# A two-layer transformer step on eight cores: less descriptor room, more context and reciprocal buffers, later products, transposes in quarters

**Profiler page.** One profiled execution on the slowest core, in us unless ns is written; L12 is line 12 of the kernel. 1 busy time (PEld: TensorE's weight loads), 2 busy tenths in 40 slices (PEclk: granted clock), 3 DMA queues, 4 the chain that ended last, 5 costly groups with the idle time before them and its releaser, 6 DMA issues.

```text
span 2030.2 us, 29599 instructions; the slowest of 8 cores (2007.1 to 2030.2 us)
## 1 busy us (share of the span) xinstructions
PE 1908.2 (94%) x9069; PEld 870.6 (43%) x9252; DVE 1037.9 (51%) x1641; ACT 935.2 (46%) x1260; POOL 419.0 (21%) x526
## 2 busy tenths in 40 slices
PE   6997988999999799989999999999999999899996
PEld 2443443444444344434444444444444444344442
DVE  0323773778798787334454444444444445443332
ACT  1333543656677563134445554545455545532221
POOL 1233332222322112011121122111211221210000
PEclk9998998999999999999999999999999999999998
DMA  9798769847853836563223223323222232853342
GB/s 149 128 156 139 158 145 172 142 104 150 155 95 63 107 91 184 107 141 56 56 49 61 53 53 63 57 54 53 51 60 54 52 63 51 168 143 148 146 164 86
DMA packets 126937, 209.33 MB, mean 103 GB/s; under 512 B 80576, under 2 KB 80576, under 8 KB 118464
## 3 DMA queue, kind: packets, MB, share of 16 engines
q0 software_dynamic: 24192, 88.09, 26.9%
q1 hardware_dynamic: 102592, 119.33, 22.8%
HBM read 227.57 MB, written 42.21 MB: 133 GB/s over the span
## 4 chain that ended last, share of the span: by engine, by line
PE 80%; DMA 10%; issue 3%; DVE 3%; POOL 2%; ACT 1%; SPq 1%; another core or an unknown queue 0%; DVEq 0%; ACTq 0%; POOLq 0%
PE pj L699 60%; PE s_ps L712 9%; PE c_ps L725 9%; DMA rr_res<-recip 3%; DMA rb<-rr_res 3%; DMA xw<-xT 2%; DMA xb_res<-z 1%; PE misc L761 1%; DVE acc L944 1%; DMA ws<-wq 1%; PE misc L745 1%; DVE z L1009 0%; POOL ctx L1102 0%; POOL small L1109 0%; DVE acc L923 0%
## 5 line engine op out<-in xcount | busy, mean ns | idle before, releaser
L839 ACT ACTIVATE pt<-s_ps,mbias 128x1024 bf16<-128x1024 f32 (+1 forms) x608 | 621.0, 1026 | 430.3 <-PE s_ps L712 408.5
L699 PE MATMUL pj<-x2T,ws 128*128 128x512 bf16 x3008 | 711.3, 381 | 10.6 <-DVE ws L1028 5.7
L699 PEld LDWEIGHTS pj<-x2T,ws 128*128 128x128 bf16 x3072 | 293.4, 98 | 345.8 <-issue 17.8
L725 PE MATMUL c_ps<-pt,v 128*128 128x512 bf16 (+3 forms) x1171 | 329.2, 360 | 25.9 <-POOL pt L1080 19.1
L699 PE MATMUL pj<-xw,ws 128*128 128x512 bf16 x1126 | 283.3, 392 | 35.7 <-DMA xw<-xT 19.8
L944 DVE TENSOR_TENSOR acc<-acc,pt 128x1024 f32<-128x1024 f32 x216 | 270.9, 1254 | 29.5 <-ACT pt L839 21.1
L699 PE MATMUL pj<-wo,ctx 128*128 128x512 bf16 x1001 | 248.2, 384 | 4.0 <-POOL ctx L1102 1.9
L699 PE MATMUL pj<-wp,ctx 128*128 128x512 bf16 x1003 | 223.8, 382 | 5.6 <-POOL ctx L1102 4.7
L1102 POOL TENSOR_TENSOR ctx<-cf,rb 128x512 bf16<-128x512 f32 x128 | 171.8, 1343 | 156.5 <-DMA rb<-rr_res 155.9
L899 DVE RECIPROCAL recip<-misc 16x32 f32<-16x32 f32 x128 | 44.0, 344 | 306.7 <-PE misc L761 291.7
L699 PEld LDWEIGHTS pj<-xw,ws 128*128 128x128 bf16 x1152 | 111.5, 100 | 168.6 <-issue 53.6
(11 more groups left out here) (68 smaller groups left out, 1033.4 us busy)
## 6 DMA issues: line engine op xcount, KB each, us to landing
rb<-rr_res SPq DMA_DIRECT2D x128, 256.0 KB, 4.1
ws<-wq POOLq DMA_DIRECT2D x56, 512.0 KB, 9.2
z<-x SPq DMA_DIRECT2D x16, 1024.0 KB, 6.6
x_res<-z SPq DMA_DIRECT2D x16, 1024.0 KB, 4.9
ws<-wqk POOLq DMA_DIRECT2D x32, 512.0 KB, 5.7
z<-x_res SPq DMA_DIRECT2D x16, 1024.0 KB, 4.9
out<-z SPq DMA_DIRECT2D x16, 1024.0 KB, 3.9
xw<-xT POOLq DMA_DIRECT2D x16, 512.0 KB, 14.9
```

Source lines behind the costliest of these rows:

```text
L699: ins = t.matmul(pj[gi % 2][:, :], lhs, rhs, start=(c == 0), stop=(c == NCH - 1))
L725: ins = t.matmul(c_ps[:, q0:q0 + n], vb[:, c * 128:(c + 1) * 128], pt[g % N_PT][:, o:o + n], start=(st.first and m == 0), stop=(st.last an ...
L839: s.activation(pt[g % N_PT][:, 0:o + n], s_ps[g % 2][:, 0:o + n], AF.Exp, bias=mbias[sid % 4][:, :]).then_inc(exp_done, 1)
```

**Old kernel.**

| what | before |
|---|---|
| median of three executions | 2043.41 us (2031.74 to 2079.46) |
| the profiled execution, time | 2031.69 us |
| its span on the slowest core (core 6) | 2030.2 us; cores 2007.1 to 2030.2 us |
| busy: TensorE matmul, VectorE, ScalarE, GpSimd | 1908.2, 1037.9, 935.2, 419.0 us |
| chain that ended last, by engine | PE 80%, DMA 10%, issue 3%, DVE 3%, POOL 2%, ACT 1%, SPq 1% |
| longest waits of TensorE by releaser | DMA xw<-xT 19.8 us, POOL mask L1080 19.1 us, DMA ws<-wq 14.9 us, DVE mhat L891 11.4 us, POOL ctx L1102 6.6 us |
| landing of a V transpose (128 x 512) | 2.5 us median of 68 |
| data moved | 209.33 MB, mean 103 GB/s |

**Task.**

```python
def attn(x, Wqkv_w, Wqkv_b, out_w, out_b):      # 16 query heads, one shared K and V head of 128
    qkv = einsum('bsd,ed->bse', x, Wqkv_w) + Wqkv_b
    scores = einsum('bqhd,bkd->bhqk', q, k) / sqrt(128)
    attn = softmax(where(causal, scores, min_val))
    ctx = einsum('bhqk,bkd->bqhd', attn, v).reshape(B, S, D_MODEL)
    return einsum('bsd,ed->bse', ctx, out_w) + out_b

def ffn(x, Wa, Wp, w_std, w_rec):               # a second attention, 16 heads with K and V of their own
    fused = x @ (Wa * col_scale[None, :])
    ...
    Qf = concatenate([Q_std, q_tail]); Kf = concatenate([K_std, k_tail])
    attn = softmax(where(causal, Qf @ Kf.T / sqrt(128), min))
    return (attn @ V).transpose(0, 2, 1, 3).reshape(B, T, C) @ Wp

x = layernorm(x + attn(x, ...))                 # x: (8, 2048, 2048) f32
x = layernorm(x + ffn(x, ...))
```

**Patch.** The region kept for software DMA descriptors is set to 8192 bytes (the default was used before; the constants began at 16928), and everything behind it moves down. In the room gained lie two more context buffers and two more reciprocal buffers; the 16 x 32 `recip` tiles go from two to four, with a semaphore each. The norm of most blocks stands 26 us behind the start of its row sum's tick in place of 16, and its reload 8 us behind in place of 6. Each `turn` is cut into four transposes of 512 columns, 3.5 us (later 2.25 us) apart on the list, in place of one per 14 us (9 us). One weight load, the four parts of each last weight matrix and one `blend` are placed on other ticks. Small constant tiles are packed together.

```diff
-CONST0 = 16928
-A0 = 19424
+SCRATCH = 8192
+CONST0 = SCRATCH + 544
+A0 = CONST0 + 2496
...
-N_CF = 4
-N_RB = 2
+N_CF = 6
+N_RB = 4
+N_REC = 4
...
-CF_BUF = [n % 8 if n < 16 else n % 4 for n in range(NB)]
+CF_BUF = [n % (N_CF + 4) if n < 16 else (n - 16) % N_CF for n in range(NB)]
...
-    do(max(_i + 1, at_time(start(_i) + (6.0 if _n < 56 else 3.5))), ("rb", _n))
-    NORM_TICK[_n] = at_time(start(_i) + (16.0 if _n < 56 else 11.0))
+    _late = _n < 56 and _n % 16 < 13
+    do(max(_i + 1, at_time(start(_i) + (8.0 if _late else 6.0 if _n < 56 else 3.5))), ("rb", _n))
+    _at = at_time(start(_i) + (26.0 if _late else 16.0 if _n < 56 else 11.0))
+    NORM_TICK[_n] = max(_at, NORM_TICK[_n - 1] if _n else 0)
...
-            do(MID0 + 11, ("weights", _l))
+            do(MID0 + 8, ("weights", _l))
...
-    _free = _t + (14.0 if _j < 8 else 9.0)
-    do(at_time(_t), ("turn", _j))
+    _gap = 3.5 if _j < 8 else 2.25
+    _free = _t + 4 * _gap
+    for _q in range(4):
+        do(at_time(_t + _gap * _q), ("turn", _j, _q))
...
-        do(GROUP_TICK[("v", H - 1, _e)] + 1, ("wp", _e, _i))
+        do(GROUP_TICK[("v", H - 1, _e)] + 1 + _i, ("wp", _e, _i))
...
-        do(HEAD_TICK[0] - 1, ("blend", 1))
+        do(HEAD_TICK[0] - 4, ("blend", 1))
...
-    nc = bass.Bass("TRN2", target_bir_lowering=False)
+    nc = bass.Bass("TRN2", target_bir_lowering=False, dynamic_dma_scratch_size=SCRATCH)
...
-    cf = [row(f"cf{i}", 30720 + 2048 * i, 512, F32) for i in range(N_CF)]
+    cf = [row(f"cf{i}", 30720 + 2048 * i if i < 4 else 62464 + 2048 * (i - 4), 512, F32) for i in range(N_CF)]
...
-    rb = [row(f"rb{i}", 38912 + 2048 * i, 512, F32) for i in range(N_RB)]
+    rb = [row(f"rb{i}", 38912 + 2048 * i if i < 2 else 66560 + 2048 * (i - 2), 512, F32) for i in range(N_RB)]
...
-        rec_out = [sem(f"rec_out{i}") for i in range(2)]
+        rec_out = [sem(f"rec_out{i}") for i in range(N_REC)]
...
-                        if i >= 2:
-                            seen.wait_ge(rec_out[i % 2], 16 * (i // 2))
-                        v.reciprocal(recip[i % 2][:, :], misc[0:16, 0:32]).then_inc(misc_out, 1)
+                        if i >= N_REC:
+                            seen.wait_ge(rec_out[i % N_REC], 16 * (i // N_REC))
+                        v.reciprocal(recip[i % N_REC][:, :], misc[0:16, 0:32]).then_inc(misc_out, 1)
...
-                    dst = x2T[w][:, :].rearrange("p (c s) -> p c s", c=NCH)[:, :, j % 4 * 128:(j % 4 + 1) * 128]
-                    y.dma_start(dst, xb_d[j * 128:(j + 1) * 128, :].rearrange("p (c f) -> p c f", c=NCH),
+                    dst = x2T[w][:, q * 2048:(q + 1) * 2048].rearrange("p (c s) -> p c s", c=4)
+                    dst = dst[:, :, j % 4 * 128:(j % 4 + 1) * 128]
+                    src = xb_d[j * 128:(j + 1) * 128, q * 512:(q + 1) * 512]
+                    y.dma_start(dst, src.rearrange("p (c f) -> p c f", c=4),
                                 transpose=True).then_inc(turned[j % 4], 16)
```

More of the change, by code:

```diff
@@ L529, in build_program @@
     rsum = [const(f"rsum{i}", [128, 32], F32) for i in range(2)]
-    recip = [const(f"recip{i}", [16, 32], F32) for i in range(2)]
+    recip = [const(f"recip{i}", [16, 32], F32) for i in range(N_REC)]
     mhat = [const(f"mhat{i}", [128, 1], BF16) for i in range(2)]
-    mbias = [const(f"mbias{i}", [128, 1], F32) for i in range(4)]
+    mbias_all = const("mbias", [128, 4], F32)
+    mbias = [mbias_all[:, i:i + 1] for i in range(4)]
     small = [const(f"small{i}", [128, 8], F32) for i in range(2)]
-    zsum4 = [const(f"zs4_{i}", [128, 4], F32) for i in range(4)]
-    zsq4 = [const(f"zq4_{i}", [128, 4], F32) for i in range(4)]
+    zsum_all = const("zs4", [128, 16], F32)
+    zsq_all = const("zq4", [128, 16], F32)
+    zsum4 = [zsum_all[:, 4 * i:4 * i + 4] for i in range(4)]
+    zsq4 = [zsq_all[:, 4 * i:4 * i + 4] for i in range(4)]
     mhalf = const("mhalf", [128, 1], F32)
@@ L684, in unit @@
                                 for i in range(4):
-                                    seen.wait_ge(turned[i], 16 * (group[2] + 1))
+                                    seen.wait_ge(turned[i], 64 * (group[2] + 1))
                     if kind in ("K", "V", "Q"):
@@ L1190, in store_sums @@
                     y.dma_start(rr_d[n, :].rearrange("(b j) -> b j", b=16),
-                                recip[n % 2][:, :]).then_inc(rec_out[n % 2], 16)
+                                recip[n % N_REC][:, :]).then_inc(rec_out[n % N_REC], 16)
                 def load_sums(n):
-                    seen.wait_ge(rec_out[n % 2], 16 * (n // 2 + 1))
+                    seen.wait_ge(rec_out[n % N_REC], 16 * (n // N_REC + 1))
                     if n >= N_RB:
@@ L1241, in store, with turn @@
                                 z[b][:, :]).then_inc(z_out[b], 16)
-                def turn(j):
+                def turn(j, q):
                     w = j // 4
@@ L1247, in turn @@
                     if j >= 4:
-                        seen.wait_ge(turned[j % 4], 16 * w)
-                    dst = x2T[w][:, :].rearrange("p (c s) -> p c s", c=NCH)[:, :, j % 4 * 128:(j % 4 + 1) * 128]
-                    y.dma_start(dst, xb_d[j * 128:(j + 1) * 128, :].rearrange("p (c f) -> p c f", c=NCH),
+                        seen.wait_ge(turned[j % 4], 64 * w)
+                    dst = x2T[w][:, q * 2048:(q + 1) * 2048].rearrange("p (c s) -> p c s", c=4)
+                    dst = dst[:, :, j % 4 * 128:(j % 4 + 1) * 128]
+                    src = xb_d[j * 128:(j + 1) * 128, q * 512:(q + 1) * 512]
+                    y.dma_start(dst, src.rearrange("p (c f) -> p c f", c=4),
                                 transpose=True).then_inc(turned[j % 4], 16)
@@ L1268, in _ @@
                         elif what[0] == "turn":
-                            turn(what[1])
+                            turn(what[1], what[2])
                         elif what[0] == "bo":
```

**Predicted.** TensorE, busy for 94% of the span, was taken to bound the kernel. Stalls 17 us plus clock 8 us less 4 us of costs made 21 us: 2043 - 21 = 2022 us, range 1995 to 2045.

**Outcome.** Change in run time: -0.6%.

The kernel after takes 2018.1 us (median of 12 executions) beside 2037.58 us for the kernel before (12 executions, three of them those of the table above). The ratio is 0.994, with a 95% interval of 0.9913 to 0.9967: 12 us faster, 7 to 18 us by the interval. Some executions of both kernels (up to 2362.29 us) ran with a lower clock on one die; ratios and means of several executions here leave them out, the medians of 2018.1 and 2037.58 us don't.

A forecast was written before the change was run, and what follows sets the result against it.

The forecast's parts named there:

- within 2%: Forecast case that the time stays within 2% of the kernel before: chance 0.77.
- the part that was to give 17 us: TensorE's stalls in three stretches, 42.6 us idle in all: 8 + 9 = 17 us counted as won.
- Descriptor room, with 48 more transposes, as a cost of 4 us: More transposes on SyncE and smaller descriptor room, where GpSimd may stand at a load: 4 us lost, an estimate.
- the way to 2050 us: GpSimd stands at loads through the first 870 us, masks come late: about 2050 us; slower by over 2%: 0.06.
- Half of 16.4 us near 700 us, by transposes in quarters: Third stretch's TensorE idle time: cutting 9.0 us transposes into four lets stores in between; half counted, 8 us.
- A third of the other 26.2 us, by later products: First two stretches' TensorE idle time: products 10 us later, four reciprocal buffers, cover half a 21 us store; 9 us won.
- The clock, 8 us: About a third of the 25 us of clock loss in the three stretches, counted as won with the stalls: 8 us.
- The 25 us behind this term: Cost of the granted clock of 0.91 in the three stretches against full speed: 0.09 x 280 = 25 us.

**Why the prediction was right in direction and range, and wrong in most of its reasons.**

**The measured outcome and its cause.** The change gains 12 us (ratio 0.994, interval 0.9913 to 0.9967), and its main cause is the smaller descriptor room. It shortens GpSimd's closing drain from 8.88 to 1.69 us, 7.2 us on every core, all of it at the very end where nothing hides it. The kernel before with that one argument changed reached 0.9949 (0.9925 to 0.9973); the change without the room, the larger buffers and the late products came to 1.0019 (0.9995 to 1.0044). The 5 us that remain beside the drain are inside the interval, and their cause stays open. They aren't stalls: TensorE's waits, in the mean of the eight cores of one execution, are 86.4 us before and 86.9 us after. In the same two executions its busy time for the same matmuls fell from 1912.1 to 1906.8 us. The late products may carry a part, since the whole change with early products gave 0.9971 (0.9955 to 0.9987), an interval that overlaps that of the whole change.

**The range and the direction.** The forecast was 2022 us from 2043 us, a gain of 21 us, in a range of 1995 to 2045; the median was 2018.1 us, and the gain by the ratio of 0.994 was 12 us, a little over half of the forecast one. The direction held, and so did "within 2%". That 2022 lies near 2018.1 us is luck: the part of the change that gave most stood in the sum as a cost, and the part that was to give 17 us gave little. TensorE's idle time in the three stretches that the forecast named (180 to 260, 260 to 360 and 650 to 750 us), mean of the eight cores, fell from 33.6 to 29.1 us, and with the smaller room alone it was 30.1 us.

**Descriptor room, with 48 more transposes, as a cost of 4 us.** For the room this step had the wrong sign: it is the gain. GpSimd was expected to stand at loads until room is free, and the way to 2050 us rested on that too. No run shows such a wait: with half and even a quarter of the room no issue took longer than 0.75 us, as before. The transposes did cost something, but as a later landing of the last of them (below). The trace of before held the other half of the answer: its last VectorE instruction ended 13.2 us ahead of the span's end on core 0, far more than the store of a tile needs (3.9 us median from issue to landing). The forecast never looked at the end of the program. The Trainium skill ("DMA: Bandwidth & Descriptors", section "SWDGE vs HWDGE vs iDMA") says that the descriptors of DMAs issued by GpSimd are written to rings in a part of SBUF set aside for them. The measured drain of 8.88, 5.12, 1.69 and 1.69 us at 16384, 12288, 8192 and 4096 bytes shows that above 8192 bytes the size of the room is also paid for in time; what GpSimd does in the drain no run here shows.

**Half of 16.4 us near 700 us, by transposes in quarters.** The mechanism was right and the size too large. A whole transpose of the layer output held SyncE's queue for 7 us ahead of a row-sum store; in quarters the reload of the row sum followed its store after 9 us in place of 19 us on core 7. From the 57th to the 61st reciprocal (one closes each block) the eight cores take 53.0 us in the mean with quarters and 56.0 us with whole transposes in otherwise the same kernel, 3 us won in place of 8. The size rested on the slowest core: core 6 had lost 16.7 us of TensorE's time between 640 and 760 us, the mean of the eight cores 10.0 us, and after the change 8.9 us.

**A third of the other 26.2 us, by later products.** The mechanism was half right. The stall between the 15th and 16th reciprocal did shrink, by 10.5 us (17.7 to 7.2), more than was counted. But the lateness did not do it: with early products it stayed at 7.2 us. The four reciprocal tiles did, since VectorE no longer idles 15 us for a store to free one of two. And the gain did not last: the 16th to the 19th take 9.7 us more (29.1 to 38.8), since the first output projection needs products whose 2 KB store still takes 21 to 24 us in that stretch. The forecast counted the stall and not the next wait on the same store. The late products did what was said of the masks: TensorE waits 7.8 us for masks in the mean of the cores, 13.1 us with early products and 15.8 us before. But it waits 21.3 us for products, 18.6 us with early ones and 11.4 us before. The Trainium skill ("DMA: Bandwidth & Descriptors", section "Issuing engines are not separate DMA queues") says that DMAs of all engines run on the same 16 DMA engines and interleave. The trace fits: the 2 KB store, 3.6 us in the median, took 23.80 us from 174.99 us on, in whose course GpSimd issued six weight loads, and the DMA share from 180 to 260 us was 0.73.

**Two waits that the change brings, not foreseen.** The quarters delay the last x2T transpose: the 64th to 66th reciprocals take 125.1 us with quarters and 120.4 us with whole transposes in otherwise the same kernel (119.9 before). The last reciprocals (126th to 128th) take 53.8 us in place of 50.2; the product that TensorE waits for there came 8.6 us late on core 5, against 4.5 us before, while its mask waits there fell from 7.0 to 2.0 us. That this comes from the moved loads of the last weights was not tested.

**The clock, 8 us.** The 25 us behind this term took the loss over all 280 us of the stretches, though TensorE was busy for 237 of them: 0.09 x 237 = 21 us. The three stretches went from 0.91 each to 0.89, 0.97 and 0.98, but on another core; in the mean of the cores they were 0.91, 0.95 and 0.96 before and 0.91, 0.97 and 0.98 after. Over the whole span the granted clock rose from a mean of 0.982 to 0.984, which is about 0.002 x 2010 = 4 us, my estimate, near the 5.3 us by which TensorE's busy time fell. So a gain of this kind, about half of the 8 us, may be real. It isn't shown to come from stalls that the change removed: the kernel with the smaller room alone has the same clock (0.984 on both dies), without any of the rescheduling.

**What to carry to other kernels.**

Look at what lies between the last matmul and the end of the span before adding up stalls in the middle: a closing drain is paid in full, and here one argument was worth more than all rescheduling: 0.9949 alone, against 1.0019 for the change without it, the larger buffers and the late products. A stall that ends at a slow transfer is only won if nothing further on waits for the same transfer; find that next consumer, and subtract what it will wait. Take the sizes of stalls from the mean of the cores, as a stall can be far larger on the slowest core of one execution than on the others: one that cost core 6 16.7 us cost the mean of the eight 10.0 us.

**What the runs showed of the hardware.**

GpSimd's closing drain took 8.88 us with 16384 bytes of descriptor room, 5.12 us with 12288, and 1.69 us with 8192 and with 4096, each on all eight cores, with the same 168 DMAs of GpSimd in each program. Issuing them cost 0.60 us each in the median at every size. A wait of 15.9 us for a store to release a 2 KB tile sat on VectorE without showing among the longest waits of TensorE: it came out there as 4.8 us for the reciprocal. Issuing one transpose of 128 x 2048 held SyncE's queue for up to 8.8 us, issuing a quarter of it for up to 3.4 us; what stands behind it in the queue is issued after that.
